# One wait of GpSimd in a graph attention kernel: from before the first gather of a quad to before its second, on one quad more

### What does this kernel compute?

```python
x_src, x_dst = x[src], x[dst]
for r in range(5):
    mask = edge_types == r
    q = einsum('eh,khd->ekd', x_dst, W_Q[r])
    k = einsum('eh,khd->ekd', x_src, W_K[r])
    v = einsum('eh,khd->ekd', x_src, W_V[r])
    logits = (q * k).sum(-1) / scale + attn_bias[r]
    exp_l = where(mask, exp(logits - segment_max(logits where mask, dst)[dst]), 0)
    attn = exp_l / (segment_sum(exp_l, dst)[dst] + 1e-12)
    out += segment_sum(attn[:, :, None] * v, dst)
h = out @ out_proj_w.T + out_proj_b + x
result = layernorm(x + layernorm(h) * gamma + beta)
```

### What does the change do?

GpSimd waited before quad m's first gather until quads 0 to m-3 had been spread (from the fourth quad on). It now waits before quad m's second gather until quads 0 to m-2 have been spread (from the third quad on). The first gather of a quad has no wait on `q_expanded` of its own. Everything else is as it was.

```diff
-                if m >= 3:
-
-                    e.wait_ge(q_expanded, m - 2)
                 if m >= KR:
                     e.wait_ge(weighed, m - KR + 1)
                     e.wait_ge(q_times_k, m - KR + 1)
...
                 q = quad_of(m)
                 for j in range(4):
+                    if j == 1 and m >= 2:
+
+                        e.wait_ge(q_expanded, m - 1)
                     e.indirect_dma_start(
                         kv[:, home(m), j, :], None, KV,
                         bass.IndirectOffsetOnAxis(kvi[:, 4 * q + j:4 * q + j + 1], 0)).then_inc(kv_in[m % 6], 16)
```

### What does the profiler show before the change?

One profiled execution on the slowest core, in us unless ns is written; L12 is line 12 of the kernel. 1 busy time (PEld: TensorE's weight loads), 2 busy tenths in 40 slices (PEclk: granted clock), 3 DMA queues, 4 the chain that ended last, 5 costly groups with the idle time before them and its releaser, 6 DMA issues.

```text
span 1117.0 us, 19032 instructions
## 1 busy us (share of the span) xinstructions
PE 905.0 (81%) x5180; PEld 804.1 (72%) x5180; DVE 996.1 (89%) x1861; ACT 533.5 (48%) x977; POOL 760.7 (68%) x850
## 2 busy tenths in 40 slices
PE   9943688798897988888887977898988778887876
PEld 4522577787787887777787866787878768886876
DVE  2677798998999999899998998999999999999996
ACT  4734544555454555545554544554544344444412
POOL 0047777777777777777777777777777777777700
PEclk9976555555555556555555565556555555555555
DMA  9987666666666566656666567656665566555600
GB/s 317 379 294 211 199 194 201 190 182 187 182 194 187 169 200 198 190 163 194 188 199 192 163 181 200 191 173 189 195 191 174 172 179 181 172 178 149 169 17 14
DMA packets 121377, 209.27 MB, mean 187 GB/s; under 512 B 22845, under 2 KB 79546, under 8 KB 121166
## 3 DMA queue, kind: packets, MB, share of 16 engines
q0 software_dynamic: 37632, 102.81, 32.1%
q1 hardware_dynamic: 82626, 102.94, 29.8%
q10 hardware_dynamic: 1008, 2.25, 0.6%
HBM read 176.92 MB, written 30.99 MB: 186 GB/s over the span
## 4 chain that ended last, share of the span: by engine, by line
DVE 32%; PE 27%; issue 22%; DMA 8%; ACT 4%; POOL 4%; DVEq 2%; SPq 1%; ACTq 0%; POOLq 0%
PE pp L1777 8%; PE pp L1730 7%; DVE pool L1309 4%; DVE pool L1231 4%; DMA ring<-KVtab,kvi 4%; DVE av L1283 4%; PE pp L1765 4%; POOL ring L1626 4%; DVE Tt L1221 3%; PE pp L539 3%; DVE LW L1243 3%; DVE pool L1338 2%; DVE pool L1209 2%; PE pp L1795 2%; DVE Yt L1295 2%
## 5 line engine op out<-in xcount | busy, mean ns | idle before, releaser
L1626 POOL DMA_INDIRECT ring<-KVtab,kvi x784 | 755.4, 964 | 301.8 <-issue 222.2
L1730 PE MATMUL pp<-qwin,pool 128*128 128x128 bf16 x2352 | 275.8, 303 | 159.4 <-ACT pool L843 79.4
L1730 PEld LDWEIGHTS pp<-qwin,pool 128*128 128x128 bf16 x2352 | 242.7, 145 | 206.5 <-ACT pool L843 113.9
L1777 PEld LDWEIGHTS pp<-ohn,av 128*128 128x128 f32 x1464 | 319.5, 320 | 24.1 <-DVE aggT L1186 22.7
L1777 PE MATMUL pp<-ohn,av 128*128 128x32 f32 x1464 | 325.1, 385 | 12.4 <-DVE aggT L1186 11.1
L1231 DVE TENSOR_TENSOR pool<-pp,ring 128x512 f32<-128x512 f32 x196 | 133.3, 680 | 41.2 <-issue 28.5
L1765 PEld LDWEIGHTS pp<-sel,pool 120*128 120x128 f32 (+1 forms) x536 | 129.9, 325 | 28.3 <-issue 27.0
L843 ACT ACTIVATE pool<-pool,one 128x512 bf16<-128x512 bf16 x196 | 141.4, 722 | 6.4
L861 ACT ACTIVATE Et<-pool 120x512 f32<-120x512 f32 (+1 forms) x66 | 41.6, 630 | 214.9 <-DVE pool L1209 214.8
L1765 PE MATMUL pp<-sel,pool 120*128 120x24 f32 (+1 forms) x536 | 130.2, 392 | 17.2 <-DVE av L1283 16.1
L839 ACT ACTIVATE pool<-rkb,npid 128x512 bf16<-128x512 bf16 x196 | 139.0, 709 | 6.9 <-PE LT L539 5.1
(11 more groups left out here) (128 smaller groups left out, 821.0 us busy)
## 6 DMA issues: line engine op xcount, KB each, us to landing
rkb<-Ktab SPq DMA_DIRECT2D x196, 128.0 KB
mk<-Mtab SPq DMA_DIRECT2D x201, 100.2 KB
qwin<-Qfast SPq DMA_DIRECT2D x196, 96.0 KB
KVtab<-pool SPq DMA_DIRECT2D x25, 640.0 KB, 5.6
ring<-KVtab,kvi POOLq DMA_INDIRECT x784
Qfast<-pool SPq DMA_DIRECT2D x21, 480.0 KB, 3.3
Qfast<-ring SPq DMA_DIRECT2D x4, 480.0 KB, 5.4
xs<-in_x_b SPq DMA_DIRECT2D x5, 320.0 KB, 4.4
```

The costliest lines, as they stand in the source:

```text
L1626: e.indirect_dma_start(kv[:, home(m), j, :], None, KV, bass.IndirectOffsetOnAxis(kvi[:, 4 * q + j:4 * q + j + 1], 0)).then_inc(kv_in[m % 6 ...
L1730: last = e.matmul(pp[2 + m % 2][:, j * C:(j + 1) * C], ohr[:, m % OR, j * C:(j + 1) * C], qwin[:, m % 2, k * C:(k + 1) * C], start=(k == 0 ...
L1777: last = e.matmul(sums_at(f), weighed_at(f)[:, j, :], hot_at(f)[:, j, :], start=(j == 0), stop=(j == 3))
```

### How fast was the old version?

| | before |
|---|---|
| time, median of 3 runs (lowest to highest) | 1123.49 us (1123.22 to 1124.53) |
| the profiled execution's own time / its span | 1118.68 us / 1117.0 us |
| VectorE (DVE) busy | 996.1 us, 89% |
| TensorE matmul (PE) busy | 905.0 us, 81% |
| GpSimd (POOL) busy | 760.7 us, 68% |
| ScalarE (ACT) busy | 533.5 us, 48% |
| GpSimd's gathers, line 1626 | 784, 964 ns each, idle before them 301.8 us |
| of that idle time: put down to issue / to the store of KVtab | 222.2 us / 63.2 us |

### What did the forecast say?

GpSimd's pauseless gathers and VectorE, 4 to 6 us behind, were taken to pace the kernel together. The sum was 1123.5 + 2.2 = 1125.7 us, after naming 1.2 to 2.2 us at the end and perhaps 0.5; range 1122.3 to 1129.5.

### Did it help?

The edit hardly moved the run time (+0.39%).

The changed kernel is slower: ratio 1.0039 with a 95% interval of 1.0029 to 1.0049. The medians are 1127.4 us after (1123.5 to 1130.74, 29 runs) and 1122.9 us before (1119.09 to 1126.72, 29 runs), 4.5 us apart. The profiled execution took 1124.28 us, with a span of 1122.5 us; both profiled executions lie some 3 to 4 us under their medians, so the traces give places and causes and the timed runs give the sizes.

The account below looks back on a forecast made before the run.

Parts of the forecast that it names:

- a delay of 1.2 to 2.2 us at the end: VectorE's last product: 1.2 us later at least from the last gather's data, 2.2 if VectorE carries its early delay along.
- the 2.2 us that were added: Added to 1123.5 us for the sum; also the net stop at the tenth gather, said to stay to GpSimd's last gather.
- The block in the third quad: Tenth gather: GpSimd waits for the first quad's spread about 2.5 us, 2.7 with the signal, net 2.2 us.
- gave back 0.4 us: Tenth gather: took 1.41 us where most take 0.95; a drained queue may return some 0.4 us of the stop.
- That a stop reaches the end: GpSimd cannot catch up: last gather ends at 1063.1 us, not 1060.90; data come at 1067.1, last product had started at 1065.9.
- a few small blocks: Later quads: the wait is met in time, only a rare TensorE hiccup blocks; adds perhaps 0.5 us.
- one reading: 145th quad: second gather starts at 799.65 us, the wanted 143rd quad was spread at 796.38 us, 3.3 us before.
- The strongest way to the other side: Held-back gathers free DMA engines for TensorE's query windows; a twelfth of 39.6 us returned would give about 1122.5 us.

### Why was the prediction right, and where it was too small?

The forecast was 1125.7 us, slower by 2.2, in a range of 1122.3 to 1129.5. Measured were 1127.4 us, slower by 4.5 against a median of 1122.9. The direction and the main step held, that stops of GpSimd's gathers make the kernel longer, but the slowing was put at half of what it is. The sum itself hides a term: a delay of 1.2 to 2.2 us at the end and 0.5 us for later stops were named, and the 2.2 us that were added do not say which of them they hold.

**The main cause.** GpSimd issues the 784 gathers at 1.25 us each without a pause, and the new wait stops it a few times until TensorE has spread a later quad. The trace after has such stops before the second gathers of the 3rd, the 125th and the 167th quad, 3.0, 1.0 and 1.7 us, where the trace before has none. What costs is the stops, and not the place of the wait. With the wait at the new place but on the old quad there were no stops and the time was that of before (ratio 0.9996, 0.9985 to 1.0007). With the new wait in the third quad alone there was one stop of 2.7 us and a ratio of 1.0020. With it in the later quads alone, stops of 2.8 us and 1.0021. Together these make 1.0041, where 1.0039 was measured. The losses come to less than the stops seen in one execution of each kernel: 4.4 us by the ratio (at most 5.5) for stops of 5.7 us, and 6.6 us (at most 9.0) for the 9.7 us that arise when the new wait is put before the first gather. So most of a stop reaches the end; that all of it does is not shown.

**The block in the third quad: right.** The forecast read from the trace before that the tenth gather started at 79.85 us and the first quad was spread only at 82.31 us, and took 2.7 us for the stop. It was 2.7 us with this wait alone and 3.0 us in the change's trace. The forecast gave back 0.4 us, because the tenth gather took 1.41 us before and a drained queue might shorten it. It did take 0.94 us, but so small a term can't be seen in the times: between profiled executions the gathers together scatter by up to 5 us (755.4 to 760.1 us).

**That a stop reaches the end: right, but not by the path that the forecast named.** It took VectorE to be 4 to 6 us behind the gathers throughout, and carried the delay over by the landing of the last gather. The trace before has VectorE further behind in the middle. For the 125th quad, the last gather started at 701.62 us and ended at 702.57, and VectorE's product started 10.2 us later. GpSimd's row, and VectorE's:

```profile
701.62 0.95 POOL L1626 DMA_INDIRECT ring<-KVtab,kvi  x1 [0.30 <-issue]
```

```profile
712.78 0.69 DVE L1231 TENSOR_TENSOR pool<-pp,ring 128x512 f32<-128x512 f32 x1
```

A stop there looks harmless. But VectorE makes up its backlog and is close behind the gathers again near the 181st to the 184th quad. In the kernel before, the last gather of the 184th quad ended at 999.29 us, and VectorE's product started 3.0 us later:

```profile
1002.27 0.69 DVE L1231 TENSOR_TENSOR pool<-pp,ring 128x512 f32<-128x512 f32 x1 [0.57 <-PE pp L1730]
```

There was no room left there for later data. The profile puts the 0.57 us down to TensorE, which had spread that quad at 1001.99 us, but the semaphore updates in the trace have the quad's last data landed at 1002.19 us, 0.08 us before the product started. In all six traces the product of the 184th quad starts 0.08 us after its data, and so do those of the 106th and the 148th. In the kernel after, the product of the 184th quad starts at 1007.83 us, its data landed at 1007.75:

```profile
1007.83 0.69 DVE L1231 TENSOR_TENSOR pool<-pp,ring 128x512 f32<-128x512 f32 x1 [1.49 <-issue]
```

From there to the last product VectorE needs 63.58 us in both kernels (1002.27 to 1065.85 and 1007.83 to 1071.41). The last gather does not set the end: before, it started at 1059.95 us and its data had landed by 1062.78, 3.1 us before the last product. The forecast had them land 4 us after the gather's end, at 1064.9 us, and so found only 1 us of room; by the 3.1 us, a delay of 2.2 us of the last gather alone would have cost nothing. That the delay arrives all the same fits the 184th quad, where VectorE had to wait for late data. In the kernel after, the gathers also stand in the chain that ended last, up to the landing of the last one of the 181st quad, and VectorE's product of that quad waits for it:

```profile
984.48 0.95 POOL ring L1626
...
986.99 0.95 POOL ring L1626
...
988.24 4.50 DMA ring<-KVtab,kvi
```

```profile
992.82 0.69 DVE L1231 TENSOR_TENSOR pool<-pp,ring 128x512 f32<-128x512 f32 x1 [0.74 <-DMA ring<-KVtab,kvi]
```

So a backlog in the middle hides a delay of the gathers for a while, and it is paid at the next meeting. The 4.50 us of the DMA piece, counted from the gather's start, also tell how a gather's row is read. "Perfetto Trace Analysis" of the Trainium skill, section on the per-instruction lifecycle, says that for a DMA issued by GpSimd the profiled window ends when the descriptors are written, not when the data have moved. The trace agrees: that gather's row lasts 0.94 us and its data land 3.6 us after the row has ended.

**The later stops: the step that failed.** The forecast gave "a few small blocks" 0.5 us and called them a rare hiccup of TensorE. They measured 2.7 us in the change's trace (1.0 and 1.7), and about 2.4 us by the times of the kernel that had the new wait in the later quads alone. That is about 2 us of the 2.3 by which the slowing was put too low. The reason for the low value was one reading: at the 145th quad the wanted spread was 3.3 us early. The trace before had the contrary to show, at the 131st quad. Its second gather started at 729.19 us, while the quad that the new wait asks for was spread at 729.42 + 1.45 = 730.87 us. With the 0.27 us that a stopped gather then still takes to start, that is a stop of 2.0 us. GpSimd's row before, and TensorE's:

```profile
729.19 0.95 POOL L1626 DMA_INDIRECT ring<-KVtab,kvi  x1 [0.31 <-issue]
```

```profile
729.42 1.45 PE L1730 MATMUL pp<-qwin,pool 128*128 128x128 bf16 x12
```

Reckoned in the same way over all quads, that trace gives stops of 2.7 us at the 3rd quad, 2.0 at the 131st, 1.0 at the 125th, 0.6 at the 137th and 0.5 at the 167th, and of 0.4 or less at three others. The 3rd, the 125th and the 167th are where the change then stopped. Nor is it a rare hiccup: in the two other kernels whose later quads keep the old wait, the stop at the 131st quad would have been 2.7 and 1.0 us. The values are not to be summed, since a stop moves all later gathers back: in the change's trace the spread wanted at the 131st quad came 1.2 us before its gather. The largest late value, 2.0 us, would have given 2.2 + 2.0 = 4.2 us, near the measured 4.5; that this is more than luck was not tried.

**The strongest way to the other side: not seen.** Held-back gathers were to bring TensorE's query windows in sooner and give back a twelfth of the 39.6 us that it waited for them. It waited 40.1 us for them after the change.

### What carries over to other kernels?

When a wait is made stricter, its margin has to be read at every turn of the loop and not at one: a wait that is met 3 us early in one turn may be 2 us late in another, and one stream's worst turns set the price. An engine that issues back to back has no slack of its own to make up a stop. A stop costs time even where the consumer is 10 us behind at that moment, if the consumer catches up once before the end; here most of the stopped time was lost. Moving the wait between two gathers cost nothing that could be measured as long as it was met (0.9985 to 1.0007).

### What did the runs show of the hardware that was not expected?

The stop at the 125th quad is not explained by TensorE alone. In the change's trace the wanted quad was spread at 699.46 us (698.01 + 1.45), before the gather could start at 700.10, and yet it started at 701.10 us; the profile calls the 1.0 us "issue". With the new wait in the later quads alone the same gather waited 2.1 us more than usual, and the spread, ended at 698.98 us, accounts for 0.8 of them with the usual 0.27 us behind it. TensorE's rows in the two traces, the change's first:

```profile
698.01 1.45 PE L1730 MATMUL pp<-qwin,pool 128*128 128x128 bf16 x12
```

```profile
697.52 1.46 PE L1731 MATMUL pp<-qwin,pool 128*128 128x128 bf16 x12
```

It is the same gather in both kernels, and none of the other traces has such a gap there. What held it for 1.0 and 1.4 us stays open; it was not tried. Two of the six traces have this gap, both of kernels with the new wait before this very gather. So the later stops go with the new wait on the later quad, while the event that ended one of them is not shown.
